# Softmax over edges: TensorE's sums and turnings alternate by units, ScalarE's copies follow a unit behind, GpSimd's scatter comes one unit later

## The chip, the core and the metric

The kernel runs on one core of one Trainium2 chip, which has eight. A core has five engines that are programmed here: TensorE (PE: matrix products and turnings, that is transposes by a matrix product with the identity), VectorE (DVE), ScalarE (ACT), GpSimd (POOL, which also issues the indirect DMAs) and SyncE (SP, which issues the others). Each engine works through its own list of instructions in order; semaphores hold an instruction back until another engine has signalled. The metric is the device time of one execution in microseconds (us). The median of three runs of the kernel before is 2807.29 us (2803.9 to 2809.32).

## The reference, cut to what matters

`x` holds 100000 nodes with 16 features, `src` and `dst` name the ends of 50000 edges (sorted by `dst`), `edge_attr_16` has 16 features for each edge. Two layers are computed, each behind a layer norm and a relu, and each added to `x`. The change lies in the first one:

```python
w_m = (efeat @ W_msg + b_msg).reshape(E, 16, 16)
w_a = (efeat @ W_attn + b_attn).reshape(E, 16, 16)
h_src = feat[src][:, :, None]
e1 = w_m * h_src
e2 = w_a * h_src
seg_max = jax.ops.segment_max(e2, dst, num_segments=N)
ex = jnp.exp(e2 - seg_max[dst])
denom = jax.ops.segment_sum(ex, dst, num_segments=N)
attn = ex / denom[dst]
ft = jax.ops.segment_sum(e1 * attn, dst, num_segments=N)
return ft.sum(axis=1)
```

The second layer is two hops of mean aggregation along the edges with small weight matrices.

## The kernel before

The program is a chain of blocks, each closed by a barrier of all engines: `setup`, `edge_softmax` (some 1250 us of the span), `first_hop`, then `hop_and_nodes`. Only `edge_softmax` is touched.

`edge_softmax` goes through the edges in NI = 49 iterations of 1024 edges. An iteration is two chunks (`q` = 0, 1) of 512 edges. The 256 channels of an edge (16 by 16) lie on the 128 partitions in two halves, so an iteration has U = 4 units: `u` = 0, 1 are the halves of chunk 0, `u` = 2, 3 those of chunk 1. `g` counts all NG = 196 units, `i = g // U`, `u = g % U`. Each engine has one loop over `g`, and a position in that loop is called a step here; steps of different engines with the same `g` need not run at the same time.

What a unit goes through, with the lines of the kernel before:

- TensorE, `transposes(i, q)` (L548): turns 4 tiles of `stage` (gathered and normed node rows, edge features) into `p_t`. `products(g)`: three matmuls from `rows`, into `p_hb` (L558), `p_e` (L563) and `p_wm` (L567). `sums(i, q)` (L578): 8 products of `ratio` of the two units of a chunk with `out_sum`, into `p_f`, signalled as `f_sum[q]`.
- ScalarE: `copy_rows` (L470, `p_t` to `rows`), `copy_hb` (L476), `weights` (L485 to L490, four passes), `reciprocal` (L497, L499: `rec` as exp of minus ln), `copy_f` (L505, `p_f` to `f_all`).
- VectorE, eight instructions for each unit: `e2_in` (L619), `s_scan` of unit g-2 (L655), `e1_in` (L625), `weigh` of g-2 (L660), `max_scan` (L640), `n_scan` of g-2 (L669), `difference` (L646), and one small instruction of the layer norm of a later iteration: in `u` = 0 the sum of squares (L274), in `u` = 1 the output `stage<-l_cc,l_rs` (L299), in `u` = 3 the sum (L262) and the centring `l_cc<-l_sm,x_all` (L266).
- GpSimd, at each step: two indirect gathers for iteration i+3 (L410), then `ratio_of(g - 3)` (L434, n times rec), then two indirect scatters of finished rows of `f_all` into `f_tab` (L425). Of eight ratios one, that of the units with g % 8 = 3, is made by VectorE instead (L677), so GpSimd makes seven in a row and leaves one out.

Tensors whose names begin with `p_` are in PSUM, the others in SBUF. `ratio`, `n`, `rec` and `s` have four buffers, one for each `u`. The wait that the prediction speaks of stands in `ratio_of`, in GpSimd's and in VectorE's:

```python
if g >= U:
    pool.wait_ge(f_sum[g % U // 2], g // U)
```

The buffer `ratio[u]` may be written only after `sums` of the iteration before has read it. The order within each engine is written out by hand, by the conditions on `u` in the loops.

Of the kernel before, what the change touches and what calls it, by code (L numbers as in the profile page):

```python
# [22 lines left out]
NI = -(-E // ITE)  # L23
# [17 lines left out]
U = 2 * Q  # L41
NG = NI * U
# [259 lines left out]
def by_vector(g):  # L302

    return (g + 1 + U) // SHARE
# [7 lines left out]
def edge_softmax(nc, gate, pool_gate, x, efeat, mask_d, f_tab, ag_tab, ident, epsc, wts, out_sum, src_t, row_t, x_all, x_full):  # L312
# [5 lines left out]
    with ctx:  # L318
# [48 lines left out]
        with nc.Block() as block:  # L367
# [32 lines left out]
            @block.gpsimd  # L400
            def _(pool):
                def gather(i, ts):

                    for t in ts:
                        if t == 0:
                            if i >= RING:
                                pool.wait_ge(x_full[i % RING], 16 * T * (i // RING))
                            pool.sem_inc(pool_gate, 1)
                        k = i * T + t
                        pool.indirect_dma_start(x_all[:, k, :], None, x, bass.IndirectOffsetOnAxis(ap=src_t[:, k:k + 1], axis=0)) \  # L410
                            .then_inc(x_full[i % RING], 16)

                def scatter(i, ts):

                    for t in ts:
                        if t % J == 0:
                            pool.wait_ge(f_copied, Q * i + t // J + 1)
                            if i == 0 and t == 0:
                                pool.wait_ge(none_stored, 16 * NR)
                                pool.wait_ge(pos_set, 1)  # L420
                            if i >= RING and t == 0:
                                pool.wait_ge(scattered[i % RING], 16 * T * (i // RING))
                            pool.sem_inc(pool_gate, 1)
                        k = i * T + t
                        pool.indirect_dma_start(f_tab, bass.IndirectOffsetOnAxis(ap=row_t[:, k:k + 1], axis=0), f_all[:, k, :], None) \  # L425
                            .then_inc(scattered[i % RING], 16)

                def ratio_of(g):
                    pool.wait_ge(rec_done, g + 1)
                    pool.wait_ge(n_done, g + 1)  # L430
                    if g >= U:
                        pool.wait_ge(f_sum[g % U // 2], g // U)
                    pool.sem_inc(pool_gate, 1)
                    nc.gpsimd.tensor_tensor(ratio[:, g % U, :], n[:, g % U, :], rec[:, g % U, :], ALU.mult).then_inc(ratio_done, 1)  # L434

                gather(1, range(T))
                nc.gpsimd.iota(none_rows[:, :, F:XW].bitcast(i32), [[0, RR], [0, 1]], base=EP, channel_multiplier=1).then_inc(none_set, 1)
                nc.gpsimd.iota(f_all[:, :, F:XW].bitcast(i32), [[1, NTL], [0, 1]], base=0, channel_multiplier=NTL).then_inc(pos_set, 1)
                for i in range(2, AHEAD):
                    gather(i, range(T))  # L440
                gathers = (range(0, 2), range(2, 4), range(4, 6), range(6, 8))
                scatters = {3: (1, range(0, 2)), 0: (2, range(2, 4)), 1: (2, range(4, 6)), 2: (2, range(6, 8))}
                for g in range(NG + 3 * U):
                    i, u = g // U, g % U
                    if i + AHEAD < NI:
                        gather(i + AHEAD, gathers[u])
                    if 0 <= g - 3 < NG and by_vector(g - 3) == by_vector(g - 4):
                        ratio_of(g - 3)
                    back, ts = scatters[u]
                    if 0 <= i - back < NI:  # L450
                        scatter(i - back, ts)
                for k in range(RING):
                    pool.wait_ge(scattered[k], 16 * T * ((NI + RING - 1 - k) // RING))

            @block.scalar
            def _(act):
                act.preload_act_table_set("natural_log_exp_and_others")

                def stage_ef(i):
                    act.wait_ge(ef_full[i % 2], 16 * (i // 2 + (2 if i == NI - 1 else 1)))  # L460
                    if i >= 2:
                        act.wait_ge(tr_done, Q * (i - 1))
                    act.activation(stage[:, i % 2, :, 0:H0].rearrange("p t (r k) -> p t r k", r=2)[:, :, :, 0:F],
                                   ef_b[:, i % 2, :, :].unsqueeze(2).broadcast_to([P, T, 2, F]), ACT.Copy).then_inc(ef_in, 1)

                def copy_rows(i, q):
                    act.wait_ge(tr_done, Q * i + q + 1)
                    if i >= 2:
                        act.wait_ge(wm_ready, U * (i - 2) + 2 * q + 2)
                    act.activation(rows[:, i % 2, q, :], p_t[:, :], ACT.Copy).then_inc(rows_done, 1)  # L470

                def copy_hb(g):
                    act.wait_ge(hb_ready, g + 1)
                    if g >= 2:
                        act.wait_ge(e1_done, g - 1)
                    act.activation(hb[:, g % 2, :], p_hb[:, :], ACT.Copy).then_inc(hb_done, 1)  # L476
# [15 lines left out]
                def reciprocal(g):  # L492
                    act.wait_ge(s_done, g + 1)
                    if g >= U:
                        act.wait_ge(ratio_done, by_pool(g - U))
                        act.wait_ge(v_ratio, by_vector(g - U))
                    act.activation(rec[:, g % U, :], s[:, g % U, :], ACT.Ln).then_inc(log_done, 1)  # L497
                    act.wait_ge(log_done, g + 1)
                    act.activation(rec[:, g % U, :], rec[:, g % U, :], ACT.Exp, scale=-1.0).then_inc(rec_done, 1)  # L499
# [12 lines left out]
                copy_rows(0, 0)  # L512
                copy_hb(0)
                copy_rows(0, 1)
                for g in range(NG + 2 * U + 1):
                    i, u = g // U, g % U
                    if 0 <= g - 2 < NG:
                        reciprocal(g - 2)
                    if u == 0 and i + 1 < NI:
                        stage_ef(i + 1)  # L520
                    if u >= 2 and i + 1 < NI:
                        copy_rows(i + 1, u - 2)
                    if g + 1 < NG:
                        copy_hb(g + 1)
                    if u == 0 and 0 < i and i + 1 < NI:
                        layernorm_rstd(nc, act, ls, i + 2, epsc, vs[:, :], lnv[:, :], rs[:, :])
                    if u == 0 and 0 <= i - 2 < NI:
                        copy_f(i - 2, 1)
                    if u == 2 and 0 <= i - 1 < NI:
                        copy_f(i - 1, 0)  # L530
                    if u == U - 1 and i + 2 < NI:
                        layernorm_squares(nc, act, ls, i + 3, cc[:, :, :], sq[:, :, :])
                    if g < NG:
                        weights(g)
                    if g == 0:
                        layernorm_squares(nc, act, ls, 2, cc[:, :, :], sq[:, :, :])
                        layernorm_rstd(nc, act, ls, 2, epsc, vs[:, :], lnv[:, :], rs[:, :])

            @block.tensor
            def _(pe):  # L540
# [28 lines left out]
                def sums(i, q):  # L569
                    pe.wait_ge(ratio_done, by_pool(U * i + 2 * q + 1))  # L570
                    pe.wait_ge(v_ratio, by_vector(U * i + 2 * q + 1))
                    if Q * i + q > 0:
                        pe.wait_ge(f_copied, Q * i + q)
                    pe.sem_inc(gate, 1)
                    for j in range(J):
                        to = (q * J + j) * F
                        for half in range(2):
                            last = nc.tensor.matmul(p_f[:, to:to + F], ratio[:, 2 * q + half, j * P:(j + 1) * P], out_sum[:, :],  # L578
                                                    start=(half == 0), stop=(half == 1))
                    last.then_inc(f_sum[q], 1)  # L580
# [1 line left out]
                transposes(0, 0)  # L582
                products(0)
                transposes(0, 1)
                for g in range(NG + 2 * U):
                    i, u = g // U, g % U
                    if g + 1 < NG:
                        products(g + 1)
                    if u == 1 and 0 <= i - 1 < NI:
                        sums(i - 1, 0)  # L590
                    if u == 1 and i + 1 < NI:
                        transposes(i + 1, 0)
                    if u == 2 and i + 1 < NI:
                        transposes(i + 1, 1)
                    if u == 3 and 0 <= i - 1 < NI:
                        sums(i - 1, 1)

            @block.vector
            def _(dve):
# [682 lines left out]
```

## Time and profile before

| what | value |
|---|---|
| median of three runs | 2807.29 us (2803.9 to 2809.32) |
| the profiled execution | 2804.65 us, span 2802.9 us |
| busy in the span | POOL 76%, PE 65%, DVE 63%, ACT 36% |
| stretch 70 to 1225 us (the softmax in its even run) | 1155 us |
| busy in that stretch | DVE 1154.91, PE 1120.22, POOL 919.84, ACT 805.39 us |
| TensorE clock granted in that stretch | 1.00 of full speed |

Busy times are sums of instructions, which may overlap a little within one engine, so a busy time near the length of the stretch says that there is little room, not that there is none. Whether an engine stands still is read from its idle time. GpSimd's indirect DMAs carry a fixed gap of 0.30 us ahead of each, which isn't counted as busy and which the profile calls issue.

### The profile page before, as it was taken

The numbers are of one execution on the slowest core, as the hardware profiler recorded it, in microseconds if no ns is written. First come the engines' busy times: TensorE is split into PE (matmuls) and PEld (weight loads), VectorE is DVE, ScalarE is ACT, GpSimd is POOL, SyncE is SP. The second block draws the span as 40 slices with busy tenths as digits, with TensorE's granted clock in tenths as the row PEclk, the third lists the DMA queues.
The fourth block names the chain that finished last, engine by engine and source line by source line (L and its number), as shares of the span: only waits on it lengthen the run. The fifth ranks groups of instructions, "written<-read, shape, count | busy, mean of one in ns | idle before, by whom it ended". The sixth has DMA issues, their size and how long they took to land. (4 is left out here: it accounts for less than half of the span.)

```text
span 2802.9 us, 24173 instructions
## 1 busy us (share of the span) xinstructions
PE 1825.0 (65%) x6014; PEld 1020.4 (36%) x6014; DVE 1759.8 (63%) x2465; ACT 1002.6 (36%) x2114; POOL 2124.5 (76%) x2138
## 2 busy tenths in 40 slices
PE   5999999999999999971222222366666634443344
PEld 2455455455455455541111111233333322222122
DVE  6999999999999999984555444322222232222221
ACT  3766766766767766750000000000000001111111
POOL 6788888888888888756777777677777777777774
PEclk9999999999999999999999999985655555556555
DMA  5331111111111111101111221111111112122221
GB/s 187 100 100 32 23 32 31 32 31 31 24 31 31 32 32 29 25 12 19 21 20 20 21 21 21 31 14 14 14 14 14 14 28 88 55 86 86 73 70 61
DMA packets 192938, 113.22 MB, mean 40 GB/s; under 512 B 137789, under 2 KB 170240, under 8 KB 191778
## 3 DMA queue, kind: packets, MB, share of 16 engines
q1 hardware_dynamic: 129086, 91.68, 11.7%
q0 software_dynamic: 62624, 19.76, 6.4%
q8 instruction: 52, 0.85, 0.1%
q14 instruction: 84, 0.69, 0.1%
q10 hardware_dynamic: 1092, 0.24, 0.0%
HBM read 72.00 MB, written 39.51 MB: 40 GB/s over the span
## 5 line engine op out<-in xcount | busy, mean ns | idle before, releaser
L1082 POOL DMA_INDIRECT ag_tab<-ag_all,row_t x391 | 384.8, 984 | 119.2 <-issue 119.2
L805 POOL DMA_INDIRECT g_all<-f_tab,src_t x391 | 379.4, 970 | 119.5 <-issue 119.5
L1069 POOL DMA_INDIRECT stage_all<-a_tab,g_all x391 | 368.9, 943 | 132.5 <-issue 118.9
L425 POOL DMA_INDIRECT f_tab<-f_all,row_t x392 | 391.3, 998 | 96.1 <-issue 91.8
L410 POOL DMA_INDIRECT x_all<-in_x,src_t x384 | 370.6, 965 | 120.2 <-issue 99.6
L563 PE MATMUL p_e<-rows,wts 17*128 17x512 f32 x392 | 402.9, 1129 | 31.0 <-ACT al L486 31.0
L558 PE MATMUL p_hb<-rows,wts 16*128 16x512 f32 x392 | 404.4, 1133 | 9.7 <-issue 3.3
L567 PE MATMUL p_wm<-rows,wts 17*128 17x512 f32 x392 | 401.4, 1125 | 3.8 <-DVE e L625 3.8
L578 PEld LDWEIGHTS p_f<-out_sum,ratio 128*128 128x128 f32 x1568 | 341.8, 330 | 152.5 <-issue 152.5
L578 PE MATMUL p_f<-out_sum,ratio 128*128 128x16 f32 x1568 | 352.2, 375 | 7.9 <-ACT f_all L505 7.9
L1223 DVE TENSOR_TENSOR_SCAN h_acc<-h_keep,h_acc,h_two 16x1024 f32<-16x1024 f32 x49 | 114.3, 2334 | 317.5 <-PE h_two L1156 301.1
L832 PE MATMUL h_pt<-ident,stage_all 128*17 128x128 f32 x392 | 91.5, 413 | 259.1 <-DVE stage_all L299 259.1
L434 POOL TENSOR_TENSOR ratio<-n,rec 128x512 f32<-128x512 f32 x171 | 217.8, 1273 | 47.3 <-DVE n L669 39.2
L640 DVE TENSOR_TENSOR_SCAN w<-p_e,w,mask_b 128x512 f32<-128x512 f32 x196 | 249.0, 1271 | 0.1
L655 DVE TENSOR_TENSOR_SCAN s<-al,s,p_p 128x512 f32<-128x512 f32 x196 | 247.9, 1265 | 0.0
L669 DVE TENSOR_TENSOR_SCAN n<-al,n,p_p 128x512 f32<-128x512 f32 x196 | 244.9, 1249 | 0.1
L485 ACT ACTIVATE p_p<-p_e 128x512 f32<-128x512 f32 x196 | 114.1, 582 | 290.0 <-DVE p_e L646 290.0
L1182 PE MATMUL h_two<-ident,n_stage 128*128 128x128 f32 x196 | 46.7, 416 | 259.7 <-issue 235.1
L287 ACT ACTIVATE h_lnv<-h_vs,epsc 128x8 f32<-128x8 f32 x49 | 14.7, 300 | 493.5 <-DVE h_vs L274 493.5
L1156 PE MATMUL h_two<-h_hid,w2g 128*16 128x128 f32 x784 | 169.9, 406 | 32.1 <-ACT h_hid L1103 32.1
L1235 DVE TENSOR_TENSOR x_all<-x_all 128x512 f32<-128x512 f32 (+1 forms) x26 | 17.3, 665 | 246.7 <-DMA x_all<-f_tab 246.7
L1099 ACT ACTIVATE h_rows<-h_four 128x256 f32<-128x256 f32 x49 | 18.8, 383 | 393.7 <-PE h_four L1144 393.7
(131 smaller groups left out, 3221.5 us busy)
## 6 DMA issues: line engine op xcount, KB each, us to landing
mask_b<-mask_d SPq DMA_DIRECT2D x49, 512.0 KB, 3.8
ag_tab<-zeros SPq DMA_DIRECT2D x8, 1568.0 KB, 8.0
x_all<-ag_tab SPq DMA_DIRECT2D x23, 512.0 KB, 3.7
f_tab<-none_rows SPq DMA_DIRECT2D x8, 833.0 KB, 9.0
x_all<-in_x,src_t POOLq DMA_INDIRECT x392, 2.4
f_tab<-f_all,row_t POOLq DMA_INDIRECT x392, 2.2
g_all<-f_tab,src_t POOLq DMA_INDIRECT x391, 2.5
stage_all<-a_tab,g_all POOLq DMA_INDIRECT x391
```

The costliest lines, as they stand in the source:

```text
L410: pool.indirect_dma_start(x_all[:, k, :], None, x, bass.IndirectOffsetOnAxis(ap=src_t[:, k:k + 1], axis=0)) \
L425: pool.indirect_dma_start(f_tab, bass.IndirectOffsetOnAxis(ap=row_t[:, k:k + 1], axis=0), f_all[:, k, :], None) \
L558: nc.tensor.matmul(p_hb[:, :], wts[H0:SK, cols], rows[H0:SK, i % 2, q, :], start=True, stop=True).then_inc(hb_ready, 1)
L563: nc.tensor.matmul(p_e[:, g % 2, :], wts[0:EK, cols], rows[0:EK, i % 2, q, :], start=True, stop=True).then_inc(wa_ready, 1)
L567: nc.tensor.matmul(p_wm[:, :], wts[M0:M0 + EK, cols], rows[M0:M0 + EK, i % 2, q, :], start=True, stop=True).then_inc(wm_ready, 1)
L578: last = nc.tensor.matmul(p_f[:, to:to + F], ratio[:, 2 * q + half, j * P:(j + 1) * P], out_sum[:, :], start=(half == 0), stop=(half == 1))
L640: nc.vector.tensor_tensor_scan(w[:, half, to + 1:to + CHUNK + 1], p_e[:, g % 2, :], mask_b[:, i % 2, lo:lo + CHUNK], w[:, half, to:to + 1] ...
L655: nc.vector.tensor_tensor_scan(s[:, g % U, :], al[:, g % 2, :], p_p[:, g % 2, :], s[:, (g + 2) % U, CHUNK - 1:CHUNK], ALU.mult, ALU.add) \
L669: nc.vector.tensor_tensor_scan(n[:, g % U, :], al[:, g % 2, :], p_p[:, g % 2, :], n[:, (g + 2) % U, CHUNK - 1:CHUNK], ALU.mult, ALU.add) \
L805: pool.indirect_dma_start(g_all[:, k, :], None, f_tab[0:N, :], bass.IndirectOffsetOnAxis(ap=src_t[:, k:k + 1], axis=0)) \
L1069: pool.indirect_dma_start(stage_all[:, k, F:LK], None, a_tab, bass.IndirectOffsetOnAxis(ap=g_all[:, k, F:XW].bitcast(i32), axis=0)) \
L1082: pool.indirect_dma_start(ag_tab, bass.IndirectOffsetOnAxis(ap=row_t[:, k:k + 1], axis=0), ag_all[:, k, :], None) \
```

## The change

TensorE's `sums` of chunk 0 move from step `u` = 1 to `u` = 2, and those of chunk 1 from `u` = 3 to `u` = 0 of the iteration after. `transposes` of chunk 1 move from `u` = 2 to `u` = 3; those of chunk 0 stay at `u` = 1. So each step has either sums or turnings. ScalarE's `copy_rows` of chunk 1 and both `copy_f` come a step later, and so do all of GpSimd's scatters. Nothing is added or taken away in VectorE's list; the code below these places moves by two lines.

```diff
-                scatters = {3: (1, range(0, 2)), 0: (2, range(2, 4)), 1: (2, range(4, 6)), 2: (2, range(6, 8))}
+                scatters = {0: (2, range(0, 2)), 1: (2, range(2, 4)), 2: (2, range(4, 6)), 3: (2, range(6, 8))}
...
-                for g in range(NG + 2 * U + 1):
+                for g in range(NG + 2 * U + 2):
...
-                    if u >= 2 and i + 1 < NI:
-                        copy_rows(i + 1, u - 2)
+                    if u == 2 and i + 1 < NI:
+                        copy_rows(i + 1, 0)
+                    if u == 0 and 0 < i < NI:
+                        copy_rows(i, 1)
...
-                    if u == 0 and 0 <= i - 2 < NI:
+                    if u == 1 and 0 <= i - 2 < NI:
                         copy_f(i - 2, 1)
-                    if u == 2 and 0 <= i - 1 < NI:
+                    if u == 3 and 0 <= i - 1 < NI:
                         copy_f(i - 1, 0)
...
-                for g in range(NG + 2 * U):
+                for g in range(NG + 2 * U + 1):
                     i, u = g // U, g % U
                     if g + 1 < NG:
                         products(g + 1)
-                    if u == 1 and 0 <= i - 1 < NI:
-                        sums(i - 1, 0)
+                    if u == 0 and 0 <= i - 2 < NI:
+                        sums(i - 2, 1)
                     if u == 1 and i + 1 < NI:
                         transposes(i + 1, 0)
-                    if u == 2 and i + 1 < NI:
+                    if u == 2 and 0 <= i - 1 < NI:
+                        sums(i - 1, 0)
+                    if u == 3 and i + 1 < NI:
                         transposes(i + 1, 1)
-                    if u == 3 and 0 <= i - 1 < NI:
-                        sums(i - 1, 1)
```

TensorE's list in the even run, before, from the last product of unit `u` = 2 on (`p_f` are sums, `p_t` turnings, the other three the products of one unit):

```order
L567 MATMUL p_wm<-rows,wts 128x512
L578 MATMUL p_f<-out_sum,ratio 128x16 x8
L548 MATMUL p_t<-ident,stage 80x128 x4
L558 MATMUL p_hb<-rows,wts 128x512
L563 MATMUL p_e<-rows,wts 128x512
L567 MATMUL p_wm<-rows,wts 128x512
L548 MATMUL p_t<-ident,stage 80x128 x4
L558 MATMUL p_hb<-rows,wts 128x512
L563 MATMUL p_e<-rows,wts 128x512
L567 MATMUL p_wm<-rows,wts 128x512
L578 MATMUL p_f<-out_sum,ratio 128x16 x8
```

The same place in the changed kernel, again from the last product of unit `u` = 2 on:

```order
L569 MATMUL p_wm<-rows,wts 128x512
L550 MATMUL p_t<-ident,stage 80x128 x4
L560 MATMUL p_hb<-rows,wts 128x512
L565 MATMUL p_e<-rows,wts 128x512
L569 MATMUL p_wm<-rows,wts 128x512
L580 MATMUL p_f<-out_sum,ratio 128x16 x8
L560 MATMUL p_hb<-rows,wts 128x512
L565 MATMUL p_e<-rows,wts 128x512
L569 MATMUL p_wm<-rows,wts 128x512
L550 MATMUL p_t<-ident,stage 80x128 x4
```

The first sums have moved behind the products of one more unit (`u` = 3), and so behind what those products wait for.

ScalarE's list at step `u` = 0 of an iteration, before (reciprocal, staging, the copy for the next unit's products, the layer norm's two, then `copy_f` and the first pass of `weights`):

```order
L497 ACTIVATE rec<-s 128x512
L499 ACTIVATE rec<-rec 128x512
L463 ACTIVATE stage<-ef_b 128x8x2x16
L476 ACTIVATE hb<-p_hb 128x512
L287 ACTIVATE l_lnv<-l_vs,epsc 128x8
L289 ACTIVATE l_rs<-l_lnv 128x8
L505 ACTIVATE f_all<-p_f 128x4x16
L485 ACTIVATE p_p<-p_e 128x512
```

The same step in the changed kernel:

```order
L497 ACTIVATE rec<-s 128x512
L499 ACTIVATE rec<-rec 128x512
L463 ACTIVATE stage<-ef_b 128x8x2x16
L470 ACTIVATE rows<-p_t 80x512
L476 ACTIVATE hb<-p_hb 128x512
L287 ACTIVATE l_lnv<-l_vs,epsc 128x8
L289 ACTIVATE l_rs<-l_lnv 128x8
L485 ACTIVATE p_p<-p_e 128x512
```

The copy of `p_t` now stands ahead of the copy of `p_hb` here, and `copy_f` is gone from this step.

GpSimd's list at the end of the block, behind its last ratio, with what stands there before (-) and after (+):

```order
 L425 DMA f_tab<-f_all,row_t 150176x17 x2
 L434 TENSOR_TENSOR ratio<-n,rec 128x512
-L425 DMA f_tab<-f_all,row_t 150176x17 x12
+L425 DMA f_tab<-f_all,row_t 150176x17 x14
 L367 UNCONDITIONAL_BRANCH
```

Two more scatters stand behind the last ratio.

## Rows read from the trace of the kernel before

**Rows 1.** Busy time of each engine (instructions) from 70 to 1225 us, clock, DMA.
```profile
70.00:1225.00 1155.00, 1120.22 (x2986) 585.45 (x2985) 1154.91 (x1537) 805.39 (x1677) 919.84 (x888) 1.00 0.17 38
```

**Rows 2.** VectorE's instructions by line, 70 to 1225 us: busy, mean ns | idle before.
```profile
L655 DVE TENSOR_TENSOR_SCAN s<-al,s,p_p 128x512 f32<-128x512 f32 x186 | 235.2, 1264 | 0.0
...
L677 DVE TENSOR_TENSOR ratio<-n,rec 128x512 f32<-128x512 f32 x24 | 16.2, 676 | 0.0
L266 DVE SCALAR_TENSOR_TENSOR l_cc<-l_sm,x_all 128x128 f32<-128x128 f32 x46 | 13.0, 282 | 0.0
L299 DVE SCALAR_TENSOR_TENSOR stage<-l_cc,l_rs 128x128 f32<-128x128 f32 x46 | 12.7, 276 | 0.0
```

**Rows 3.** GpSimd's instructions by line, 70 to 1225 us, same columns.
```profile
L425 POOL DMA_INDIRECT f_tab<-f_all,row_t x372 | 371.9, 1000 | 90.7 <-issue 86.8 <-PE p_f L578 4.0
L410 POOL DMA_INDIRECT x_all<-in_x,src_t x352 | 340.2, 967 | 107.3 <-issue 91.1 <-ACT rec L499 16.1
L434 POOL TENSOR_TENSOR ratio<-n,rec 128x512 f32<-128x512 f32 x164 | 208.9, 1274 | 40.0 <-DVE n L669 32.4 <-issue 2.9
```

**Rows 4.** Waits by engine and line, 20 to 1265 us: total, times, longest.
```profile
ACT p_p L485 <- DVE p_e L646: 290.0, 195, 2.6
...
ACT hb L476 <- PE p_hb L558: 71.9, 97, 2.2
```

**Rows 5.** VectorE in order of time, an iteration from 600 us on: start, length.
```profile
601.82 0.65 DVE L625 TENSOR_TENSOR e<-p_wm,hb 128x512 f32<-128x512 f32 x1
...
604.38 1.24 DVE L669 TENSOR_TENSOR_SCAN n<-al,n,p_p 128x512 f32<-128x512 f32 x1
...
607.92 0.65 DVE L625 TENSOR_TENSOR e<-p_wm,hb 128x512 f32<-128x512 f32 x1
...
609.10 0.27 DVE L299 SCALAR_TENSOR_TENSOR stage<-l_cc,l_rs 128x128 f32<-128x128 f32 x1
...
614.03 0.65 DVE L625 TENSOR_TENSOR e<-p_wm,hb 128x512 f32<-128x512 f32 x1
...
617.00 1.24 DVE L669 TENSOR_TENSOR_SCAN n<-al,n,p_p 128x512 f32<-128x512 f32 x1
...
621.92 0.27 DVE L266 SCALAR_TENSOR_TENSOR l_cc<-l_sm,x_all 128x128 f32<-128x128 f32 x1
```

**Rows 6.** GpSimd in order of time, two ratios of the same stretch.
```profile
606.89 1.27 POOL L434 TENSOR_TENSOR ratio<-n,rec 128x512 f32<-128x512 f32 x1
...
618.42 1.26 POOL L434 TENSOR_TENSOR ratio<-n,rec 128x512 f32<-128x512 f32 x1
```

**Rows 7.** TensorE in order of time, same stretch.
```profile
608.72 2.04 PE L567 MATMUL p_wm<-rows,wts 17*128 17x512 f32 x2
610.70 3.60 PE L578 MATMUL p_f<-out_sum,ratio 128*128 128x16 f32 x16
```

**Rows 8.** GpSimd in the first hop, two indirect gathers.
```profile
1305.82 0.94 POOL L805 DMA_INDIRECT g_all<-f_tab,src_t  x1 [0.30 <-issue]
1307.07 1.25 POOL L805 DMA_INDIRECT g_all<-f_tab,src_t  x1 [0.30 <-issue]
```

**Rows 9.** VectorE at the same time.
```profile
1306.81 0.69 DVE L874 TENSOR_TENSOR h_under<-h_dst,h_until 98x512 f32<-98x512 int32 x1
```

**Rows 10.** VectorE near the start of the block, its last wait there.
```profile
61.41 0.70 DVE L619 TENSOR_TENSOR p_e<-p_e,hb 128x512 f32<-128x512 f32 x1 [0.43 <-ACT hb L476]
```

**Rows 11.** ScalarE in order of time, one `copy_rows`.
```profile
622.07 0.57 ACT L470 ACTIVATE rows<-p_t 80x512 f32<-80x512 f32 x1
```

**Rows 12.** GpSimd at the end of the block, in order of time.
```profile
1246.74 1.26 POOL L434 TENSOR_TENSOR ratio<-n,rec 128x512 f32<-128x512 f32 x1 [0.26 <-ACT f_all L505]
1248.16 1.01 POOL L425 DMA_INDIRECT f_tab<-f_all,row_t  x1 [0.15 <-issue]
...
1262.10 0.96 POOL L425 DMA_INDIRECT f_tab<-f_all,row_t  x1 [0.30 <-issue]
1271.90 0.15 POOL L798 IOTA h_until<- 98x23 int32 x1 [8.84 <-POOLq L367]
```

## Prediction

> **What bounds the kernel now.** I read the busy times by stretch first. From 70 to 1225 us, where the softmax block runs evenly, VectorE is busy for 1154.91 of 1155 us [rows 1]. The groups by line confirm it: every one of its lines there has 0.0 us of idle time ahead of it (0.1 in one), the four shown stand for all [rows 2]. So VectorE sets the pace of this block, and nothing that the other engines save can shorten it; they matter only if they come too late for VectorE. ScalarE has room: it stands idle 290 us ahead of its `weights`, waiting for VectorE, 1.5 us in each of 195 units [rows 4]. GpSimd has hardly any: in that stretch its three kinds of work take 371.9 + 340.2 + 208.9 us and the gaps ahead of its DMAs 90.7 + 107.3 us more, 1119 of 1155 us, and of its waits for VectorE (32.4 us) most lie after its gathers have ended [rows 3].
>
> Then I read one iteration in order of time, since the change moves a wait and the question is how late it comes. `n_scan` of the unit whose ratio is first in a run of seven ends at 617.00 + 1.24 = 618.24; GpSimd's ratio starts at 618.42, 0.18 behind it [rows 5, 6]. The seventh ratio of a run starts at 606.89, 1.27 behind the end of its `n_scan` at 605.62 [rows 5, 6]. So GpSimd falls behind by 1.09 us over a run, I take it evenly, 0.18 for each ratio, and catches up where VectorE makes the eighth ratio. A ratio lasts 1.27 us, so it has ended at the latest 2.54 us behind `n_scan`. Two VectorE instructions come later than that: L266 at 621.92, 3.68 behind `n_scan`, and L299 at 609.10, 3.48 behind it [rows 5]. They matter below, since they read two tensors in SBUF.
>
> **The change part by part.** *Work.* No instruction is added or removed; what moves is order.
>
> *TensorE's sums of chunk 0.* They now follow the products of `u` = 3, whose last one waits for `e1_in` of `u` = 2. Before, `p_wm` started 0.15 us behind the end of `e1_in` (608.57 to 608.72), the sums 1.98 us behind that, and took 3.60 us [rows 5, 7]. Now `e1_in` ends at 614.03 + 0.65 = 614.68, so `p_wm` starts at 614.83, the sums at 616.81, and they end at 620.41. The ratio of the next unit `u` = 0 must wait for them (`f_sum[0]`): with the same 0.18 us of signalling it starts at 620.59, 2.35 behind `n_scan` instead of 0.18.
>
> *The sums of chunk 1* now follow the products of `u` = 1: `e1_in` ends at 601.82 + 0.65 = 602.47, so the sums start at 604.60 and end at 608.20, and the ratio of `u` = 2, which needs `f_sum[1]`, starts at 608.38 at the earliest, 2.76 behind `n_scan` instead of 1.27 or less.
>
> So GpSimd runs some 1.5 to 2.2 us later against VectorE. Queued behind the waiting ratio are its two scatters, the next gathers and ratios. By itself that costs nothing: the gathers are three iterations ahead, `n_scan` and `reciprocal` need a ratio four units later (25 us), and TensorE's sums need the second ratio of a chunk well over 10 us after it.
>
> *What the later ratios meet.* Each ratio reads `n` and `rec` from SBUF for 1.27 us. The big VectorE instructions read one tensor in SBUF and one in PSUM, and a ratio beside them costs nothing: L655, beside which one runs in nearly every unit, shows no idle time and a mean of 1264 ns, like the other scans [rows 2]. L299 (`l_cc`, `l_rs`) and L266 (`l_sm`, `x_all`) read two tensors in SBUF. No ratio meets them before. What such a meeting does is seen in the first hop, the other way round: VectorE's L874, with two SBUF operands, starts at 1306.81 and ends at 1307.50; GpSimd's gather that starts meanwhile, at 1307.07, takes 1.25 us instead of 0.94 [rows 8, 9]. It is held by 0.31 us and then needs its full rest: one of the two holds, the other stands still. For a ratio that is running when L299 or L266 comes up, the bounds are nothing (VectorE isn't held) and until the ratio's end. I take the end, as the mirror of the nearest row.
>
> The Trainium skill (SBUF — State Buffer, "Who interferes with whom") says so for both directions: a VectorE instruction with two SBUF inputs and a GpSimd instruction that reads SBUF share one read interface, and whichever is first keeps it for its whole length. The trace agrees for VectorE first (the 0.31 us); no row here shows GpSimd first. By the rule the sum is the one below; without it, by what the row shows alone, it would be that of the first rival.
>
> Over a run of seven ratios (two iterations), the first starts 2.35 behind and ends 3.62 behind, 0.06 ahead of L266. The third is a `u` = 2: at least 2.76, so it ends 4.03 behind, and L299, due at 3.48, is held 0.55 us. The fifth meets L266: 2.76 + 0.37 - 0.55 = 2.58, it ends at 3.85, which holds L266 0.17 us. The seventh meets L299: 2.58 - 0.17 + 0.37 = 2.78, ends at 4.05, holds it 0.57 us. The second, fourth and sixth meet neither. That is 1.29 us for two iterations, and there are about 23 such pairs: **+29.7 us**.
>
> *ScalarE.* `copy_rows` of chunk 1 now lies ahead of `copy_hb` at `u` = 0; its 0.57 us [rows 11] goes into the idle time ahead of `weights` in the even run. At the start of the block VectorE once waits for that `copy_hb` (0.43 us at 61.41 [rows 10]), so there the copy comes on top: +0.5 us (bounds 0 and 0.6). The copies from `p_f` follow the sums by a step and hold nobody.
>
> *GpSimd's scatters.* Two fewer stand ahead of the even run's waits, two more behind the last ratio: 14 for 12. These run back to back, 1.27 us apart (1248.16 to 1262.10 for twelve), and the barrier to the next block follows them, with the next block's first GpSimd instruction at 1271.90 [rows 12]. So +2.5 us (bounds: 0, if the last sums were later than the scatters; 4.7, if the last ratios also keep the 2.2 us of delay).
>
> Sum: 29.7 + 0.5 + 2.5 = +32.7 us. The profiled execution took 2804.65 us, which makes 2837.4; from the median, 2807.29, it makes 2840.0. I take 2839.
>
> **The rivals.** *VectorE is not held (not slower).* GpSimd waits for the sums, nobody notices, and only start and end remain: +3.0 us, 2808 to 2810, within 0.2% (5.6 us, about what a measurement of this kernel can tell from no change). For it: no row shows a ratio holding VectorE. Against it: the gather held by L874 shows that something is shared, and exclusively. It decides at (5.6 - 3.0) / 23 = 0.11 us for two iterations: if the three meetings together cost VectorE less, the result is "same". Chance 0.27.
>
> *The change evens out TensorE and that pays.* ScalarE waits 71.9 us in all for `p_hb`, 97 times [rows 4], half of them behind sums and turnings in one step. If that were on the path, up to 71.9 us would go: 2735. Against it: VectorE has no idle time, so these waits end in ScalarE's own slack. Chance 0.04.
>
> *TensorE's sums make VectorE wait for products.* Sums now stand ahead of the products for `u` = 2, which can start at 608.2 and end 2.0 later, with the copy of `p_hb` done at about 610.9. `e2_in` of that unit lies one scan and one product (1.26, 0.65) ahead of its `e1_in` at 614.03 [rows 5], at about 612.1. So 1.2 us are left. If each iteration lost 1 us there, it would be 47 us more, 2855 even without any hold. Chance 0.05.
>
> *GpSimd becomes the bound.* If it lost 2.2 us in each pair and never caught up, that would be 50 us, of which its last three iterations, without 24 gathers of 1.27 us, give back 30: about 2828. Against it: a delay moves its phase once and isn't added again. Chance 0.03.
>
> **How the numbers follow.** The forecast, ratios holding VectorE, has a chance of 0.61. Its own range is 2822 to 2862: half the holds (the signal or the read ends earlier than the record), or each of the three meetings longer by 0.3 us (23 x 0.9 = 21 us). The likely error is in the 2.35 and 2.76, since a shift of the sums by 0.3 us shifts every hold by as much. The range for 8 in 10 must take in the first rival as well: 2806 to 2862. Slower by over 0.2%: the forecast (0.61), the last two rivals (0.08) and a little of the first (0.02): 0.71. Same: the rest of the first, 0.25. Faster: 0.04.
>
> **What would show it.** In the changed profile: idle time ahead of L434 ended by TensorE's sums, once or more in each pair of iterations; ratios 2.3 to 2.8 us behind `n_scan`; L299 and L266 with a mean well over 276 and 282 ns, or idle time ahead of them; VectorE's other lines unchanged; the last scatter some 2.5 us further behind the last ratio. The forecast is wrong if L299 and L266 keep their means while ratios run beside them, or if ratios start as early as before, because sums end earlier than worked out. VectorE idle ahead of L619 or L625 would point to TensorE.

## The result and the profile after

The changed kernel takes 2842.89 us in the median of four runs (2840.01 to 2845.16), the kernel before, with one run more, 2807.94 us. The ratio is 1.0126, with a 95% interval of 1.0109 to 1.0144: slower by 35 us. Forecast were 2839 us and a range of 2806 to 2862, so time and direction were met; one wait, the hold that follows from it and the tail were sized too small, as told below.

The profiled execution took 2845.16 us. Its VectorE lines from 70 to 1250 us answer to [rows 2] (busy, mean ns | idle before):

```profile
L657 DVE TENSOR_TENSOR_SCAN s<-al,s,p_p 128x512 f32<-128x512 f32 x185 | 233.7, 1263 | 0.0
...
L299 DVE SCALAR_TENSOR_TENSOR stage<-l_cc,l_rs 128x128 f32<-128x128 f32 x46 | 35.1, 764 | 0.0
L266 DVE SCALAR_TENSOR_TENSOR l_cc<-l_sm,x_all 128x128 f32<-128x128 f32 x46 | 24.3, 527 | 0.0
L679 DVE TENSOR_TENSOR ratio<-n,rec 128x512 f32<-128x512 f32 x24 | 16.2, 675 | 0.0
L274 DVE TENSOR_REDUCE l_vs<-l_sq 128x8 f32<-128x128 f32 x46 | 12.3, 268 | 0.0
```

L299 has gone from 276 to 764 ns and L266 from 282 to 527. Nothing else on VectorE has changed, and there is still no idle time ahead of any line. That is the thing to see: a VectorE instruction that is held isn't shown as waiting. The hold is inside the instruction's own length, and the busy share, which looks as full as before, contains it. Found are (764 - 276) x 46 = 22.4 us and (527 - 282) x 46 = 11.3 us, together 33.7.

GpSimd's ratios in the same stretch answer to the last of [rows 3]; the idle time ahead of them has a new cause, TensorE's sums:

```profile
L434 POOL TENSOR_TENSOR ratio<-n,rec 128x512 f32<-128x512 f32 x162 | 206.6, 1275 | 73.7 <-PE p_f L580 63.0 <-issue 4.5
```

In order of time around 600 us, first VectorE (start, length):

```profile
605.12 0.66 DVE L627 TENSOR_TENSOR e<-p_wm,hb 128x512 f32<-128x512 f32 x1
...
607.49 1.25 DVE L671 TENSOR_TENSOR_SCAN n<-al,n,p_p 128x512 f32<-128x512 f32 x1
...
612.40 0.78 DVE L266 SCALAR_TENSOR_TENSOR l_cc<-l_sm,x_all 128x128 f32<-128x128 f32 x1
...
619.01 0.27 DVE L274 TENSOR_REDUCE l_vs<-l_sq 128x8 f32<-128x128 f32 x1
...
620.39 1.25 DVE L671 TENSOR_TENSOR_SCAN n<-al,n,p_p 128x512 f32<-128x512 f32 x1
...
624.52 0.68 DVE L662 TENSOR_TENSOR p_p<-p_p,e 128x512 f32<-128x512 f32 x1
625.11 0.79 DVE L299 SCALAR_TENSOR_TENSOR stage<-l_cc,l_rs 128x128 f32<-128x128 f32 x1
```

and GpSimd at the same time:

```profile
610.69 0.96 POOL L410 DMA_INDIRECT x_all<-in_x,src_t  x1 [0.30 <-issue]
611.77 1.26 POOL L434 TENSOR_TENSOR ratio<-n,rec 128x512 f32<-128x512 f32 x1
...
618.07 1.29 POOL L434 TENSOR_TENSOR ratio<-n,rec 128x512 f32<-128x512 f32 x1
...
624.49 1.26 POOL L434 TENSOR_TENSOR ratio<-n,rec 128x512 f32<-128x512 f32 x1
```

The ratio of 624.49 starts 2.85 us behind its `n_scan` (ended at 621.64) and ends at 625.75. L299 comes up at 625.11 in the middle of it and ends at 625.90, with its usual 0.27 us from 625.63 on. L266 at 612.40 meets the ratio of 611.77 in the same way. Between them L274, as small, but with one tensor as its input, comes up at 619.01 beside the ratio of 618.07 and takes its 0.27 us. L274 is another operation, so the contrast is not of the inputs alone; but `weigh` (L662) at 624.52, with two inputs of which one lies in PSUM, also starts beside a running ratio, and takes its usual 0.68 us. What the held ones have and these two lack is two inputs in SBUF.

TensorE's sums in the same stretch, which answer to the second of [rows 7], now end at 611.48 and 624.21; the ratios of 611.77 and 624.49, the fifth and the seventh of a run, follow by 0.28 to 0.29 us:

```profile
607.89 3.59 PE L580 MATMUL p_f<-out_sum,ratio 128*128 128x16 f32 x16
...
620.61 3.60 PE L580 MATMUL p_f<-out_sum,ratio 128*128 128x16 f32 x16
```

The start of the block answers to [rows 10]:

```profile
61.84 0.70 DVE L621 TENSOR_TENSOR p_e<-p_e,hb 128x512 f32<-128x512 f32 x1 [0.55 <-ACT hb L476]
```

`e2_in` starts 0.43 us later than before. And the end, GpSimd's rows answering to [rows 12]:

```profile
1281.42 1.27 POOL L434 TENSOR_TENSOR ratio<-n,rec 128x512 f32<-128x512 f32 x1
1282.86 1.01 POOL L425 DMA_INDIRECT f_tab<-f_all,row_t  x1 [0.17 <-issue]
1284.17 1.33 POOL L425 DMA_INDIRECT f_tab<-f_all,row_t  x1 [0.31 <-issue]
...
1299.70 0.95 POOL L425 DMA_INDIRECT f_tab<-f_all,row_t  x1 [0.30 <-issue]
1309.66 0.15 POOL L800 IOTA h_until<- 98x23 int32 x1 [9.01 <-POOLq L367]
```

with VectorE's own last ratio beside them:

```profile
1283.98 0.69 DVE L679 TENSOR_TENSOR ratio<-n,rec 128x512 f32<-128x512 f32 x1
```

VectorE's last ratio started at 1249.75 before, so VectorE ends 34.2 us later (33.7 of holds, 0.4 of the start). The next block starts 1309.66 - 1271.90 = 37.8 us later, so the tail has grown by 3.5. The rest of the 40.5 us by which this profile's span is longer, 2.7 us, lies behind this block and within what runs of one kernel differ by (5 us here).

### The profile page after: what moved, and what is told of

The parts are those of the page before. It is cut to its first block and busy times, and to the rows that moved or that the text cites. A ratio compares the mean times of both kernels' runs of the same rounds, so it can differ in the third digit from the quotient of the medians.

```text
span 2843.4 us, 24173 instructions
## 1 busy us (share of the span) xinstructions
PE 1888.7 (66%) x6014; PEld 1054.6 (37%) x6014; DVE 1793.5 (63%) x2465; ACT 1003.0 (35%) x2114; POOL 2129.3 (75%) x2138
## 5 line engine op out<-in xcount | busy, mean ns | idle before, releaser
L657 DVE TENSOR_TENSOR_SCAN s<-al,s,p_p 128x512 f32<-128x512 f32 x196 | 247.6, 1263 | 0.0
L565 PEld LDWEIGHTS p_e<-rows,wts 17*128 17x128 f32 x392 | 97.4, 307 | 166.6 <-issue 166.6
```

The costliest lines, as they stand in the source:

```text
L565: nc.tensor.matmul(p_e[:, g % 2, :], wts[0:EK, cols], rows[0:EK, i % 2, q, :], start=True, stop=True).then_inc(wa_ready, 1)
L657: nc.vector.tensor_tensor_scan(s[:, g % U, :], al[:, g % 2, :], p_p[:, g % 2, :], s[:, (g + 2) % U, CHUNK - 1:CHUNK], ALU.mult, ALU.add) \
```

## The experiments

All ratios are against the kernel before, run on the same chip in the same session (median 2804.72 us for the first four, 2804.91 us for the last two). "The hold" is the theory of the forecast, that a running ratio makes L299 and L266 stand still; its rival is that the new order on TensorE, ScalarE and GpSimd costs by itself, and that the longer L299 and L266 only come with it.

### Two sets of ratio buffers

```diff
-        ratio = sb("ratio", [P, U, CHUNK])
+        ratio = sb("ratio", [P, 2 * U, CHUNK])
...
-                    if g >= U:
-                        pool.wait_ge(f_sum[g % U // 2], g // U)
+                    if g >= 2 * U:
+                        pool.wait_ge(f_sum[g % U // 2], g // U - 1)
```

(with the indices of `ratio`, and VectorE's ratio, to match)

> The changed kernel with eight buffers of ratio instead of four, so that a ratio waits for the sums of two iterations before. All orders stay as changed. Theory of the hold: ratios start 0.2 to 1.3 us behind n_scan again, L299 and L266 fall back to about 0.28 us, and of the 34.9 us only the later tail (about 3 us, two more scatters behind the last ratio) and the start (0.4 us) remain: about 2811 us. Rival, the new orders on TensorE, ScalarE and GpSimd cost by themselves: about 2843 us as in the changed kernel.

Measured: 2809.11 us, ratio 1.0014 (1.0004 to 1.0024). VectorE's lines, 70 to 1250 us:

```profile
L299 DVE SCALAR_TENSOR_TENSOR stage<-l_cc,l_rs 128x128 f32<-128x128 f32 x46 | 12.8, 278 | 0.0
L266 DVE SCALAR_TENSOR_TENSOR l_cc<-l_sm,x_all 128x128 f32<-128x128 f32 x46 | 12.8, 277 | 0.0
```

Ratios start 0.2 to 1.3 us behind `n_scan` as before. With every order as changed, the wait for a free buffer alone carries all but about 4 us of the loss. What is left fits the tail, which here is 2.7 us longer than before (VectorE's last ratio at 1249.37, the next block at 1274.21).

### TensorE's sums back in their old steps

```diff
-                    if u == 0 and 0 <= i - 2 < NI:
-                        sums(i - 2, 1)
+                    if u == 1 and 0 <= i - 1 < NI:
+                        sums(i - 1, 0)
...
-                    if u == 2 and 0 <= i - 1 < NI:
-                        sums(i - 1, 0)
+                    if u == 3 and 0 <= i - 1 < NI:
+                        sums(i - 1, 1)
```

> The changed kernel with TensorE's sums put back to steps u = 1 and u = 3 (beside the turnings); ScalarE's copies and GpSimd's scatters stay a step later. Theory of the hold: the sums end early enough, ratios start 0.2 to 1.3 us behind n_scan, no hold, about 2811 us. Rival, the later copies and scatters cost: 2843 us.

Measured: 2808.35 us, ratio 1.0009 (0.9999 to 1.0018); L299 and L266 at 271 and 270 ns. The later copies and scatters, which this kernel keeps, cost nothing that shows beside the tail. It also bears on the rival that more room for TensorE would pay: here sums and turnings meet in both odd steps, and ScalarE's wait for `p_hb` from 70 to 1250 us is 88.1 us, where it was 68.5 before the change and 57.0 behind it. The time is no longer for that, as VectorE has no more than 0.1 us of idle time ahead of any line in this trace either. Nor does the even order pay by itself: the kernel with two sets of buffers has it without the hold, and isn't faster than the kernel before.

```profile
ACT hb L476 <- PE p_hb L560: 88.1, 95, 1.3
```

### VectorE's two instructions earlier in the unit

```diff
-                small = ((None, "sqsum"), (None, "out"), (None, None), ("sum", "cent"))
+                small = ((None, "sqsum"), ("out", None), (None, "sum"), ("cent", None))
...
-                    here, at = small[u], i + (2 if u == 3 else 1)
+                    here, at = small[u], i + (2 if u >= 2 else 1)
+                    if g in (2, 3):
+                        here = ((None, None), ("sum", "cent"))[g - 2]
```

> The changed kernel with VectorE's two instructions that read two SBUF tensors put earlier in the unit: L299 and L266 directly behind s_scan, 2.4 us behind n_scan, and the sum L262 a unit earlier (but for the first iteration). Same work on VectorE; GpSimd's ratios start as late as in the changed kernel. Theory of the hold: they now start ahead of the ratio (2.43 to 3.03 us behind n_scan), so VectorE isn't held, their means go back to about 0.28 us, the time is 2811 us (up to 2815 if the ratio of the first in a run comes up beside L266). Rival, the late ratios or the orders cost in another way: about 2843 us.

Measured: 2811.22 us, ratio 1.0019 (1.0009 to 1.0028). Here GpSimd still waits for the sums (41.2 us of idle time ahead of its ratios, 63.0 in the changed kernel), and but for a few its ratios start 2.35 to 3.85 us behind `n_scan`, mostly later than in the changed kernel, yet VectorE isn't held:

```profile
L266 DVE SCALAR_TENSOR_TENSOR l_cc<-l_sm,x_all 128x128 f32<-128x128 f32 x46 | 12.3, 267 | 0.0
L299 DVE SCALAR_TENSOR_TENSOR stage<-l_cc,l_rs 128x128 f32<-128x128 f32 x46 | 12.2, 266 | 0.0
```

Where the first ratio of a run comes up while L266 is running, it is the ratio that takes a little longer (1.32 us here, 1.26 in the mean of these before the change):

```profile
571.61 0.26 DVE L266 SCALAR_TENSOR_TENSOR l_cc<-l_sm,x_all 128x128 f32<-128x128 f32 x1
```

```profile
571.68 1.32 POOL L434 TENSOR_TENSOR ratio<-n,rec 128x512 f32<-128x512 f32 x1
```

So neither the order on the three engines nor the lateness of the ratios costs the 34 us; the meeting does, with the ratio first.

### The kernel before, with late ratios

```diff
                     pool.wait_ge(n_done, g + 1)
+                    pool.wait_ge(s_done, min(g + 2, NG))
```

> The kernel before, all orders as before, with one wait more: GpSimd's ratio of a unit waits for the s_scan of the next unit, so it starts at the earliest some 2.55 us behind n_scan. Theory of the hold: the ratios hold L299 by 0.4 us and every second L266 by 0.4 us, 1.26 us for two iterations, 29 us in all and 1 us at the end: about 2838 us. Rival, the new orders cost, not the late ratio: 2808 to 2810 us.

Measured: 2845.77 us, ratio 1.0146 (1.0129 to 1.0162). One wait in the otherwise unchanged kernel before brings the whole loss, and 8 us more than the 2838 expected: its ratios start 2.63 to 3.04 us behind `n_scan`, a few later, so the first one of a run now reaches L266 as well (held by 0.13 us), and the other three meetings hold for some 0.5 us each instead of 0.4.

```profile
L299 DVE SCALAR_TENSOR_TENSOR stage<-l_cc,l_rs 128x128 f32<-128x128 f32 x46 | 36.0, 782 | 0.0
L266 DVE SCALAR_TENSOR_TENSOR l_cc<-l_sm,x_all 128x128 f32<-128x128 f32 x46 | 27.7, 602 | 0.0
```

(782 - 276) x 46 + (602 - 282) x 46 = 38.0 us; VectorE's last ratio, at 1287.98, is 38.2 us later than before.

### Later still

```diff
                     pool.wait_ge(n_done, g + 1)
+                    pool.wait_ge(r_done, min(g + 2, NG))
```

> The changed kernel with one wait more: GpSimd's ratio of a unit also waits for the weigh of the next unit, which ends just ahead of L299 and L266, so each ratio starts later still, some 3.75 us behind n_scan instead of 2.4 to 3.0, and behind the start of L299 (3.47) and L266 (3.66). Theory of the hold: what counts is which of the two starts first, so the later ratio costs less than the late one: L299 and L266 back to about 0.28 us, time 3 to 7 us over the kernel before (tail, start, and the last ratio later by 1 to 2 us). Rival, late ratios cost by being late: more than the changed kernel's 35 us.

Measured: 2808.82 us, ratio 1.0016 (1.0007 to 1.0026). The ratios start 3.8 to 5.1 us behind `n_scan`, and the loss is gone. VectorE, then GpSimd:

```profile
609.17 0.27 DVE L299 SCALAR_TENSOR_TENSOR stage<-l_cc,l_rs 128x128 f32<-128x128 f32 x1
...
622.00 0.27 DVE L266 SCALAR_TENSOR_TENSOR l_cc<-l_sm,x_all 128x128 f32<-128x128 f32 x1
```

```profile
610.80 1.28 POOL L435 TENSOR_TENSOR ratio<-n,rec 128x512 f32<-128x512 f32 x1
...
622.34 1.26 POOL L435 TENSOR_TENSOR ratio<-n,rec 128x512 f32<-128x512 f32 x1
```

The ratio of 622.34 starts behind the end of L266 (622.27), and that of 610.80 behind the end of L299, so they no longer meet. This run thus shows that being late isn't what costs; which of two that meet stands still, it doesn't show. Ratios 2.4 to 3.0 us late cost 35 us over the kernel, ratios 4 to 5 us late about 4, and these lie in the tail: VectorE's last ratio starts at 1249.64, no later than before, and the next block at 1277.16, 5.3 us later.

### L299 alone moved ahead

```diff
-                small = ((None, "sqsum"), (None, "out"), (None, None), ("sum", "cent"))
+                small = ((None, "sqsum"), ("out", None), (None, None), ("sum", "cent"))
```

> The changed kernel with L299 alone moved ahead, directly behind s_scan; L266 stays behind weigh. Theory of the hold: L299 is free (0.27 us). GpSimd's lateness is then no longer cut back by L299's holds, so the fifth ratio of a run comes 3.1 to 3.4 us behind n_scan and holds every second L266 by 0.6 to 0.9 us instead of 0.5; L266 mean 0.57 to 0.72 us; 14 to 21 us in all, time 17 to 24 us over the kernel before. Rival, two fixed costs that add: L266 keeps its 0.50 us of hold (11 us in all), 15 us over the kernel before.

Measured: 2828.86 us, ratio 1.0090 (1.0073 to 1.0107), 24 us. The two holds don't simply add: a hold sets VectorE back against GpSimd and so shortens the next one. With L299 free, GpSimd's own queue sets the start of the fifth ratio of a run (0.02 us behind the gather ahead of it): 3.18 to 3.47 us behind `n_scan` instead of 3.03, and every second L266 is held by 0.7 to 0.95 us instead of 0.5.

```profile
L266 DVE SCALAR_TENSOR_TENSOR l_cc<-l_sm,x_all 128x128 f32<-128x128 f32 x46 | 31.4, 683 | 0.0
L299 DVE SCALAR_TENSOR_TENSOR stage<-l_cc,l_rs 128x128 f32<-128x128 f32 x46 | 12.0, 260 | 0.0
```

One such meeting, VectorE and GpSimd:

```profile
606.34 1.21 DVE L266 SCALAR_TENSOR_TENSOR l_cc<-l_sm,x_all 128x128 f32<-128x128 f32 x1
```

```profile
606.11 1.28 POOL L434 TENSOR_TENSOR ratio<-n,rec 128x512 f32<-128x512 f32 x1
```

The ratio started 0.23 us ahead and ends at 607.39; L266 is held for 0.94 us of it and ends at 607.55.

## Why the prediction was right, and where it was off

*VectorE sets the pace.* Right: it has no idle time between 70 and 1250 us in the changed kernel either.

*The ratios wait for the sums.* Right, and nearly in size, for the first and the third ratio of a run: 2.43 us behind `n_scan` (2.35 forecast) and, but for one, 2.78 to 2.84 (2.76). The wait was worked out from three rows of the profile before, the end of `e1_in`, the start of its matmul and the length of the sums; the ratio follows the end of the sums by 0.28 us where 0.18 was taken. The first ratio of a run ends 0.03 to 0.05 us into L266 and doesn't hold it, as near a miss as was forecast (0.06 us ahead). That the fifth and the seventh ratio wait for the sums as well was left out of the sum; this is the step that failed, and it shows in the size of the holds.

*The mirror of the row.* The step on which all hung was taken from a row of the opposite direction (VectorE's L874 holding a gather). It was right: the ratio holds L299 and L266 to about its end. The Trainium skill's rule (SBUF — State Buffer, "Who interferes with whom") that whichever starts first keeps the shared read interface for its whole length is borne out for GpSimd first by L299's 0.79 us, but for the last 0.12 us of the ratio. That the order of start decides is borne out by the kernel with both instructions ahead, where L266 came 0.07 us ahead of the ratio and took 0.26 us. The rivals without a hold, with TensorE late for VectorE, and with TensorE's evenness paying have fallen; so has GpSimd as the bound, whose lag is back at 2.43 us at the start of every run of seven.

*The size of the holds.* Third and seventh meetings: 0.55 and 0.57 us forecast, 0.4 to 0.5 measured, as the hold ends 0.12 us ahead of the ratio's end. The fifth: 0.17 forecast, 0.50 measured. This step missed. The forecast let the fifth ratio start by GpSimd's queue, 2.58 us behind `n_scan`, and took the 2.35 for the whole wait for the sums of chunk 0. But 2.35 was read in an iteration in which VectorE makes its own ratio between `e1_in` and `n_scan`, here in the kernel before:

```profile
615.21 0.67 DVE L677 TENSOR_TENSOR ratio<-n,rec 128x512 f32<-128x512 f32 x1
```

It puts `n_scan` off by 0.60 us. Every other iteration has none: there `n_scan` ends 2.96 us behind the end of `e1_in` instead of 3.56, before the change and after it, so by the forecast's own terms the sums let the fifth ratio start 2.95 us behind `n_scan` at the earliest. Measured are 3.03: the ratio of 611.77 starts 0.28 us behind the sums and 0.12 behind the gather ahead of it, while a ratio that waits for nothing but its queue starts 0.01 to 0.03 behind. GpSimd's queue alone would have come to nearly the same, about 2.94 (an estimate from these gaps), since it doesn't fall behind evenly: before the change the lag goes from 0.3 to 0.9 us between the third and the fifth, where 0.37 was added. The seventh was worked out from the queue at 2.78 and starts 2.84 behind by the sums, so that its number came near by luck. In sum the holds are 33.7 us against 29.7: the fifth adds some 7.5, and the shorter third and seventh take 3.3 away.

*The tail.* 2.5 us forecast, 3.5 measured. Two more scatters are 2.53; the last ratio starts 0.75 us behind its `n_scan` instead of 0.30, as its queue is later; and one scatter takes 1.33 us instead of 0.96, held in turn by VectorE's own ratio (L679 at 1283.98, two inputs in SBUF). So here GpSimd is the one that stands still. Before the change the scatter came up first, and neither was longer:

```profile
1249.47 0.96 POOL L425 DMA_INDIRECT f_tab<-f_all,row_t  x1 [0.30 <-issue]
```

```profile
1249.75 0.69 DVE L677 TENSOR_TENSOR ratio<-n,rec 128x512 f32<-128x512 f32 x1
```

*The start.* 0.5 us forecast, 0.43 measured. The wait in the row grew only from 0.43 to 0.55 us, since VectorE itself came 0.3 us later. How much of it is the copy of `p_t` stays open: the kernel with two sets of buffers has the copy in the same place, and its `e2_in` starts at 61.30, 0.11 us earlier than before the change.

## What to carry to other kernels

Before moving work between engines, ask of each elementwise GpSimd instruction that reads SBUF what VectorE runs beside it then. Here, with two tensors in SBUF as VectorE's inputs, the one that came second stood still (L299 took 0.79 us instead of 0.27); with one of them in PSUM neither did (`weigh` 0.68 us, the scans 1263 ns as before). The cost lies in the meeting and not in the lateness, so here it was undone by a further buffer, by putting the short instruction ahead, and even by starting the other one later. A wait that comes back in every iteration is worked out for each kind of iteration: one VectorE instruction of 0.60 us more or less ahead of `n_scan` let the ratio start 2.43 or 3.03 us behind it. And such a stall is found by the mean length of a line, since idle time, waits and busy shares don't show it.

## What the runs showed of the hardware

The hold ends a little ahead of the holder's record: L299 resumes at 625.90 - 0.27 = 625.63, 0.12 us ahead of the ratio's end at 625.75, and a ratio that ends 0.03 to 0.05 us into L266 doesn't lengthen it (0.27 us). A hold can take three quarters of the holder: L266's longest regular one is 0.95 us of a 1.28 us ratio. And that small instruction (128 by 128 elements, 0.27 us) stood still for more than three times its own length. With an indirect DMA of GpSimd, in the two places shown, only one side stood still: begun behind VectorE's ratio, a scatter took 1.33 us instead of 0.96; begun 0.28 us ahead of it, it left VectorE's ratio at 0.69.
